# Top-2 experts of three of four batches computed on routed slot tiles, the fourth batch dense

**Profiler page.** One profiled execution on the slowest core, in us unless ns is written; L12 is line 12 of the kernel. 1 busy time (PEld: TensorE's weight loads), 2 busy tenths in 40 slices (PEclk: granted clock), 3 DMA queues, 4 the chain that ended last, 5 costly groups with the idle time before them and its releaser, 6 DMA issues.

```text
span 444.5 us, 7123 instructions; the slowest of 8 cores (434.3 to 444.5 us)
## 1 busy us (share of the span) xinstructions
PE 341.5 (77%) x2900; PEld 262.7 (59%) x2900; DVE 257.3 (58%) x693; ACT 144.6 (33%) x194; POOL 86.9 (20%) x127
## 2 busy tenths in 40 slices
PE   4849898788167996673889888478719999988995
PEld 4526676557145753362567677355518886787685
DVE  0443796545249334675596366849905657857843
ACT  1574211441002254423035730113341247322410
POOL 2655234732002123211110210800000010000000
PEclk9968999868658689687789989879967999999998
DMA  7000000009710000006000000420050000000000
GB/s 188 19 1 0 2 2 3 24 1 256 174 28 0 5 13 1 0 14 57 1 4 2 1 1 0 51 22 12 14 59 1 1 4 14 0 1 1 13 0 13
DMA packets 11101, 11.20 MB, mean 25 GB/s; under 512 B 892, under 2 KB 10300, under 8 KB 10812
## 3 DMA queue, kind: packets, MB, share of 16 engines
q1 hardware_dynamic: 11068, 10.74, 12.2%
HBM read 6.97 MB, written 0.52 MB: 17 GB/s over the span
## 4 chain that ended last, share of the span: by engine, by line
PE 48%; DVE 23%; DMA 8%; SPq 8%; ACT 5%; POOL 4%; issue 3%; POOLq 0%; DVEq 0%; ACTq 0%
PE ps L504 46%; DMA Qst_attn<-parts_attn 5%; DVE hx L1194 5%; SPq L474 4%; SPq L472 4%; DVE nmax_attn L1103 3%; DMA arena<-arena 2%; DMA k_proj<-in_k_proj 1%; ACT pT_attn L1320 1%; DVE arena L938 1%; DVE arena L982 1%; POOL arena L1446 1%; POOL fc2s L1446 1%; DVE arena L981 1%; DMA Qst_attn<-mT_attn 1%
## 5 line engine op out<-in xcount | busy, mean ns | idle before, releaser
L504 PE MATMUL ps<-arena 64*64 64x64 f32 (+11 forms) x890 | 57.0, 265 | 13.5 <-DMA arena<-arena 9.1
L1194 DVE TENSOR_SCALAR hx<-ps,fc1bs 128x256 f32<-128x256 f32 x128 | 55.1, 478 | 17.4 <-PE ps L504 17.2
L504 PE MATMUL ps<-fc2s,hx 128*128 128x128 f32 x512 | 64.2, 282 | 0.0
L504 PEld LDWEIGHTS ps<-fc2s,hx 128*128 128x128 f32 x512 | 61.9, 198 | 0.4 <-issue 0.2
L504 PEld LDWEIGHTS ps<-arena 64*64 64x64 f32 (+5 forms) x890 | 40.1, 149 | 26.5 <-issue 10.8
L504 PE MATMUL ps<-nx2T_attn,fc1s 128*128 128x256 f32 x192 | 52.8, 418 | 1.8 <-DVE hx L1194 1.2
L1353 ACT ACTIVATE hx<-hx 128x1024 f32<-128x1024 f32 x32 | 33.6, 1055 | 34.3 <-DVE hx L1194 34.2
L504 PEld LDWEIGHTS ps<-nx2T_attn,fc1s 128*128 128x128 f32 x192 | 37.2, 207 | 11.2 <-DVE hx L1194 5.5
L1206 DVE SCALAR_TENSOR_TENSOR acc<-ps,gatesm,acc 128x128 f32<-128x128 f32 x64 | 21.8, 348 | 31.4 <-PE ps L504 31.1
L1103 DVE TENSOR_REDUCE nmax_attn<-ps 128x2 f32<-128x512 f32 (+1 forms) x36 | 23.0, 681 | 22.6 <-PE ps L504 22.6
L504 PE MATMUL ps<-Kst_attn,Qst_attn 96*128 96x128 bf16 (+1 forms) x96 | 15.3, 274 | 26.3 <-DMA Qst_attn<-parts_attn 23.5
(11 more groups left out here) (312 smaller groups left out, 551.5 us busy)
## 6 DMA issues: line engine op xcount, KB each, us to landing
fc1s<-in_fc SPq DMA_DIRECT2D x1, 2048.0 KB, 9.8
fc2s<-in_fc SPq DMA_DIRECT2D x1, 2048.0 KB, 16.2
Qst_attn<-parts_attn SPq DMA_DIRECT2D x18, 64.0 KB
Kst_attn<-parts_attn SPq DMA_DIRECT2D x18, 64.0 KB
arena<-arena SPq DMA_DIRECT2D x12, 64.0 KB
k_gates<-in_k_gates SPq DMA_DIRECT2D x1, 517.0 KB, 6.3
out_dram<-xo SPq DMA_DIRECT2D x4, 128.0 KB, 1.8
arena<-in_x_T SPq DMA_DIRECT2D x3, 128.0 KB, 2.0
```

The source lines that it names most:

```text
L504: return nc.tensor.matmul(o, l, r, start=start, stop=stop, skip_group_check=onto)
L1194: last = V.tensor_scalar(hx[:, e, f, :], bank[6 + (u + 1) % 2][:, k * N:(k + 1) * N], fc1bs[:, e * FC + f:e * FC + f + 1], None, ALU.add)
```

**Starting point.**

| | before |
|---|---|
| median of 3 runs | 444.1 us (443.48 to 468.2) |
| profiled execution, time | 446.26 us |
| its span, slowest core | 444.5 us (cores 434.3 to 444.5) |
| TensorE busy | 341.5 us (77%), 2900 matmuls |
| VectorE busy | 257.3 us (58%) |
| ScalarE busy | 144.6 us (33%) |
| GpSimd busy | 86.9 us (20%) |
| DMA | 11.20 MB, mean 25 GB/s |

**Reference program.**

```python
x = _layernorm(x + attn_ref(x))          # gated slot attention, batch by batch: a scan over 256 tokens
# the second layer, shapes of one core: x is [4, 256, 128]
nx = _layernorm(x, ln1_w, ln1_b)
x = x + _causal_attention(nx, Wqkv, bqkv, Wo, bo)          # 16 heads of 8
nx2 = _layernorm(x, ln2_w, ln2_b)
gate_logits = nx2 @ gate_W                                  # 8 experts
topk_vals, topk_idx = jax.lax.top_k(gate_logits, 2)
gate_w = jax.nn.softmax(topk_vals, axis=-1)
dense_gates = jnp.sum(jax.nn.one_hot(topk_idx, 8) * gate_w[..., None], axis=-2)
for e in range(8):
    h = jax.nn.gelu(jnp.einsum('bsd,fd->bsf', nx2, fc1_w[e]) + fc1_b[e], approximate=False)   # 512 wide
    y = jnp.einsum('bsf,df->bsd', h, fc2_w[e]) + fc2_b[e]
    moe_out = moe_out + y * dense_gates[..., e:e + 1]
x = _layernorm(x1 + (x + moe_out))       # x1 is this layer's input
```

**Change tried.** For batches 0 to 2 (six tiles of 128 tokens, two experts for each token) the dense `up` and `down` go. Once batch 2 is gated, `plan` counts how many tokens each expert has and gives each token two slots; expert e owns slot tile e, and what exceeds 128 tokens of an expert goes to 11 further tiles, whose expert is known only at run time. Pool scatters the normalised tokens to the slots in DRAM (`send`, 12 indirect DMAs), SyncE loads each slot tile back (`ld`), TensorE transposes it (`xt`), and `up`, `gelu` and `down` work on 128 slots and one expert. The weights of the 11 further tiles come by indirect DMA into a ring of four (`wl`). Each result is stored in DRAM, Pool gathers two rows for each token (`get`, 12 indirect DMAs), and VectorE adds them with their gates (`cmb`). Batch 3 stays dense; its `up` and `down` units are now mixed, with the results of `down` in banks 3 and 5. The slots are cleared by one DMA early on. Batches 0, 1 and 2 keep their normalised tokens and their gating in buffers of their own, gating has extra small VectorE steps that record the choices, some semaphores are merged, W steps fall from 48 to 29, and the whole order is a new one.

```diff
--- before.py
+++ after.py
+SB = B - 1
+ST = SB * T
+STATIC = NE
+DYNAMIC = (2 * SB * N - NE) // 128
+SLOT_TILES = STATIC + DYNAMIC
+WROW = 2 * F + FC
+RING = 4
...
+B3.s5 B3.s6 B3.s7 B3.s8 E0.send1 E0.send2 E0.send3 E0.ld0 E0.send4 B3.av1 B3.s9 B3.s10 B3.av2 E0.ld1 E0.xt0 E0.up0
+E0.send5 E0.xt1 B3.s11 E0.ld2 E0.xt2 E0.ld3 E0.ld4 E0.send6 E0.send7 E0.ld5 E0.up1 E0.send8 E0.send9 E0.send10
+E0.gelu0 B3.av3 E0.gelu1 E0.gelu2 E0.xt3 E0.ld6 E0.up2 E0.down0 E0.xt4 E0.ld7 E0.down1 E0.up3 E0.xt5 E0.ld8 E0.gelu3
...
+E0.get5 E0.get6 E0.get7 E0.down15 E0.xt18 E0.gelu17 E0.down16 E0.up18 B3.gt E0.gelu18 E0.down17 E0.get8 E0.down18
+B3.btwo M3.up0 E0.get9 E0.get10 M3.up1 M3.gelu0 M3.up2 M3.up3 M3.gelu1 M3.down0 M3.down1 M3.up4 M3.up5 M3.gelu2
+M3.down2 M3.down3 M3.up6 M3.up7 M3.gelu3 M3.down4 M3.down5 M3.up8 M3.up9 M3.gelu4 M3.down6 M3.down7 M3.up10 E0.get11
+E0.cmb0 M0.end0 M0.end1 M3.up11 M3.gelu5 M3.down8 M3.down9 E0.cmb1 M1.end0 M3.up12 M1.end1 E0.cmb2 M3.up13 M3.gelu6
+M3.down10 M3.down11 M3.up14 M2.end0 M3.up15 M2.end1 M3.gelu7 M3.down12 M3.down13 M3.down14 M3.down15 M3.end0 M3.end1
...
+            def ld(_, n):
+                if n == 0:
+                    sp.wait_ge(s_sent, 16 * 2 * ST)
+                if n >= 2:
+                    sp.wait_ge(s_xt_ps, n - 1)
+                sp.dma_start(xg[:, n % 2], x_slots[n * 128:(n + 1) * 128, :]).then_inc(s_slots_in[n % 2], 16)
+            def edown(_, n):
+                sp.wait_ge(s_ey_copied, n + 1)
+                sp.dma_start(y_slots[n * 128:(n + 1) * 128, :], ysb[:, n % 2]).then_inc(s_ey_stored[n % 2], 16)
...
+            sp.wait_ge(s_gsa_filled, N_GSA_FILLED)
+            sp.dma_start(x_slots.rearrange("(n p) d -> p n d", p=128), zeros[:].unsqueeze(1).broadcast_to([128, SLOT_TILES, 128]))\
+                .then_inc(s_slots_cleared, 16)
...
+            def plan(_):
+                pe.wait_ge(s_chosen_ready, SB)
+                mm(bank[6][:, 0:(ST + 1) * NE], earlier[:], chosen[:].rearrange("p t e -> p (t e)"), True, False)
+                mm(bank[6][:, 0:(ST + 1) * NE], ones[:], so_far[:, 0:ST + 1, :].rearrange("p t e -> p (t e)"), False, True)\
+                    .then_inc(s_rank_ps, 1)
...
+            def xt(_, n):
+                pe.wait_ge(s_slots_in[n % 2], 16 * (n // 2 + 1))
+                if n == 0:
+                    pe.wait_ge(s_b2_ready, nth(SB - 1))
+                else:
+                    pe.wait_ge(s_slotT_ready, n)
+                nc.tensor.transpose(bank[4][:, 0:128], xg[:, n % 2], ident[:]).then_inc(s_xt_ps, 1)
+            def eup(_, n):
+                pe.wait_ge(s_slotT_ready, n + 1)
+                if n == 0:
+                    pe.wait_ge(s_plan_ready, 2)
+                    pe.wait_ge(s_expert_consts_in, 16 * N_EXPERT_CONSTS)
+                if n >= 2:
+                    pe.wait_ge(s_h_raw, n - 1)
+                if n < STATIC:
+                    w = fc1s[:, n, :]
+                else:
+                    j = n - STATIC
+                    w = wring[:, j % RING, 0:F]
+                    pe.wait_ge(s_weights_in[j % RING], 16 * (j // RING + 1))
+                for f in range(FC):
+                    last = mm(bank[6 + n % 2][:, f * 128:(f + 1) * 128], w[:, f * 128:(f + 1) * 128], xgT[:, n % 2])
+                last.then_inc(s_f1_ps, 1)
+            def edown(_, n):
+                pe.wait_ge(s_h_ready, n + 1)
+                if n >= 2:
+                    pe.wait_ge(s_ey_copied, n - 1)
+                w = fc2s[:, n] if n < STATIC else wring[:, (n - STATIC) % RING, F:2 * F].rearrange("p (f n) -> p f n", f=FC)
+                for f in range(FC):
+                    last = mm(bank[3 + 2 * (n % 2)][:, 0:128], eh[:, n % 2, f, :], w[:, f, :], f == 0, f == FC - 1)
+                last.then_inc(s_y_ps, 1)
...
+            def plan(_):
+                dve.wait_ge(s_rank_ps, 1)
+                rank = bank[6][:, 0:ST * NE].rearrange("p (t e) -> p t e", e=NE)
+                count = bank[6][:, ST * NE:(ST + 1) * NE]
+                levels = SB * T - 1
+                own(V.tensor_tensor(over, count.unsqueeze(2).broadcast_to([128, NE, levels]),
+                                    full128[:].unsqueeze(1).broadcast_to([128, NE, levels]), ALU.is_gt))
+                own(V.tensor_reduce(novf, over, AX_X, ALU.add))
...
+                V.tensor_copy(slots, slotk).then_inc(s_plan_ready, 1)
+                own(V.tensor_tensor(passed, upto[:, NE:2 * NE].unsqueeze(1).broadcast_to([128, DYNAMIC, NE]),
+                                    tile_at[:].unsqueeze(2).broadcast_to([128, DYNAMIC, NE]), ALU.is_le))
+                own(V.tensor_reduce(expert, passed, AX_X, ALU.add))
+                own(V.tensor_scalar(expert, expert, NE - 1.0, 128.0, ALU.min, ALU.mult))
+                V.tensor_scalar(wrow, expert, row[:, 0:1], None, ALU.add).then_inc(s_plan_ready, 1)
+            def xt(_, n):
+                dve.wait_ge(s_xt_ps, n + 1)
+                if n >= 2:
+                    dve.wait_ge(s_f1_ps, n - 1)
+                V.tensor_scalar(xgT[:, n % 2], bank[4][:, 0:128], ln2c[:, 0:1], ln2c[:, 1:2], ALU.mult, ALU.add)\
+                    .then_inc(s_slotT_ready, 1)
+            def eup(_, n):
+                dve.wait_ge(s_f1_ps, n + 1)
+                if n == 0:
+                    dve.wait_ge(s_expert_consts_in, 16 * N_EXPERT_CONSTS)
+                if n >= 2:
+                    dve.wait_ge(s_y_ps, n - 1)
+                if n < STATIC:
+                    b1 = fc1bs[:, n * FC:(n + 1) * FC]
+                else:
+                    j = n - STATIC
+                    dve.wait_ge(s_weights_in[j % RING], 16 * (j // RING + 1))
+                    b1 = wring[:, j % RING, 2 * F:2 * F + FC]
+                V.tensor_tensor(eh[:, n % 2], bank[6 + n % 2].rearrange("p (f n) -> p f n", f=FC),
+                                b1.unsqueeze(2).broadcast_to([128, FC, 128]), ALU.add).then_inc(s_h_raw, 1)
+            def cmb(_, b):
+                dve.wait_ge(s_got, 16 * 2 * ST)
+                for k in range(2):
+                    for t in range(T):
+                        last = V.scalar_tensor_tensor(x1[:, b, t], got[:, k, T * b + t], gate01[:, T * b + t, k:k + 1], x1[:, b, t],
+                                                      ALU.mult, ALU.add)
+                    own(last)
 
...
+            def egelu(_, n):
+                act.wait_ge(s_h_raw, n + 1)
+                h = eh[:, n % 2].rearrange("p f n -> p (f n)")
+                X.activation(h, h, ACT.Gelu).then_inc(s_h_ready, 1)
+            def edown(_, n):
+                act.wait_ge(s_y_ps, n + 1)
+                if n >= 2:
+                    act.wait_ge(s_ey_stored[n % 2], 16 * (n // 2))
+                X.activation(ysb[:, n % 2], bank[3 + 2 * (n % 2)][:, 0:128], ACT.Copy).then_inc(s_ey_copied, 1)
...
+            def send(_, i):
+                t, k = divmod(i, 2)
+                if i == 0:
+                    pool.wait_ge(s_plan_ready, 1)
+                    pool.wait_ge(s_nh2_ready, SB)
+                    pool.wait_ge(s_slots_cleared, 16)
+                P.indirect_dma_start(out=x_slots, out_offset=bass.IndirectOffsetOnAxis(ap=slots[:, k * ST + t:k * ST + t + 1], axis=0),
+                                     in_=nh2[:, t, :], in_offset=None).then_inc(s_sent, 16)
+            def wl(_, j):
+                if j == 0:
+                    pool.wait_ge(s_plan_ready, 2)
+                if j >= RING:
+                    pool.wait_ge(s_y_ps, STATIC + j - RING + 1)
+                P.indirect_dma_start(out=wring[:, j % RING, :], out_offset=None, in_=w_rows,
+                                     in_offset=bass.IndirectOffsetOnAxis(ap=wrow[:, j:j + 1], axis=0))\
+                    .then_inc(s_weights_in[j % RING], 16)
+            def get(_, i):
+                t, k = divmod(i, 2)
+                if i == 0:
+                    for r in range(2):
+                        pool.wait_ge(s_ey_stored[r], 16 * len(range(r, SLOT_TILES, 2)))
+                P.indirect_dma_start(out=got[:, k, t, :], out_offset=None, in_=y_slots,
+                                     in_offset=bass.IndirectOffsetOnAxis(ap=slots[:, k * ST + t:k * ST + t + 1], axis=0))\
+                    .then_inc(s_got, 16)
```

More of the change, by code:

```diff
@@ L76 @@
[L76 to L85, removed]
@@ new lines @@
+A3.r1 B1.pr2 A3.ov0 A3.ov1 B1.nh2 A3.og B1.lg B1.gate B1.gt B1.btwo B2.x1c A3.ot B2.nht A3.pr B2.pqk A3.x1 W0.w22
+B3.x1c B3.nht W0.w23 B3.pqk B2.sc0 W0.w24 B2.sc1 B2.sc2 B2.sc3 B2.sc4 B2.sc5 B2.sc6 B2.sc7 B2.sc8 B2.sc9 B2.sc10
+B2.sc11 B2.mt B2.s0 B2.s1 B2.s2 B2.s3 B2.s4 W0.w25 B2.av0 B2.s5 B2.s6 B2.s7 B2.s8 B2.av1 B2.s9 B2.s10 B2.av2 B2.s11
+B3.sc0 B2.av3 B2.tr0 B2.tr1 B3.sc1 B3.sc2 B2.at B3.sc3 B2.pr2 W0.w26 B3.sc4 W0.w27 B3.sc5 W0.w28 B2.nh2 B3.sc6 B2.lg
+B3.sc7 B2.gate B2.gt B2.btwo E0.plan E0.send0 B3.sc8 B3.sc9 B3.sc10 B3.sc11 B3.mt B3.s0 B3.s1 B3.s2 B3.s3 B3.s4 B3.av0
@@ L145, in build @@
         w2qk, w2v, w2o = ka["w2_qk"].rearrange("p (j n) -> p j n", j=2), ka["w2_v"], ka["w2_o"]
```

(81 more changed lines are left out.)

267 lines of the change are left out of this document (135 added, 132 removed).

**Predicted.** TensorE was taken as the bound around 333 to 371 us and nearly so at the end. Gating at 322, plan, scatters and first load to 348, slots 53 to 401, dense batch 3 33 and ends 3: 437 us, range 420 to 457.

**Effect.** The edit cost 3.5% of the run time.

The changed kernel took 458.48 us (median of 4, 456.71 to 463.25) against 444.65 us before: a ratio of 1.035, 95% interval [1.020, 1.051]. The profiled execution took 456.71 us. The ratio leaves out slow executions, of which one of the kernel before, at 468.2 us, is an example. The mean over the cores hides what matters: in every execution of the changed kernel the median core of one die ended 9 to 16 us after that of the other, while before both dies ended together (438.6 and 438.4 us).

The account below looks back on a forecast made before the run.

Parts of the forecast that it names:

- gathers hide behind it, and the ends cost 3: End of the kernel: token gathers run behind dense batch 3's matmuls at no cost; the ends add 3 us.
- Gating of batch 2 earlier, at 320 us: Before the third gating: 38 us of expert matmuls gained, 12 from batch 3's probabilities moved; 370 to 320, 322 with bookkeeping.
- Plan and scatters: Behind the third gating: plan 6 us, twelve scatters 16, last landing and first slot load 4; slots start near 348.
- attention hides in this: Between gating and first slot tile: batch 3's attention runs during plan and scatters, up to about 348 us.
- Nineteen slot tiles at 2.7 us, from 348 to 401 us: Slot stage: nineteen expert tiles, with batch 3's rest between, take 53 us and end at 401.
- Dense batch 3 and the ends in 36 us: After the slots: dense batch 3 takes 33 us with little TensorE idling against 46 before, ends 3; finish at 437.
- the sign: Whole kernel: faster by over 2% had chance 0.45, within 2% 0.32, slower 0.23.
- The rival I named: Scatters over 2 us each, slot tiles 3.5 us; slots end near 425, kernel 460 us; no own chance, slower 0.23.
- 54 us of TensorE time: Expert matmuls of batches 0 to 2: 48 tiles become 19, about 100 us become 46 with slot transposes.

**Why the prediction was wrong.**

**The main cause.** The kernel was forecast at 437 us and took 458.5. It is slower because, during and right behind Pool's indirect DMAs, the compute engines of the four cores of one die wait for nothing that the trace shows: stretches without any work of 2 to 8 us in sum behind the scatters and weight gathers, and up to 6 us behind the token gathers, with shorter waits around these. From the last slot store to the end such a core takes 49 to 52 us, a core of the other die 41. The slowest core of the changed kernel was one of those four in every execution. With the 35 transfers as plain DMAs of the same sizes, issued by SyncE, the kernel took 442.4 us against 457.8 for the unedited one on the same chip. Issued as plain DMAs by Pool, in the same places, it took 439.65 us, 1.5% under the kernel before (interval 0.4 to 2.6%); that was on a chip where the unedited kernel did not run. With everything plain but the token gathers it took 447.9 us, and one die stood still only behind those gathers; with only the token gathers plain, by SyncE, 449.3 us against 458.5 on the same chip. The list of token rows is not the cause, since neighbouring rows took 458.5 us just the same. How an indirect transfer stops other engines, and why on one die only (cores 0 to 3 on at least two chips, 4 to 7 on a third), was not found. Nor is it known whether the recording of the trace takes part: records of semaphore updates are missing on exactly the cores that stall, and every time here comes from an execution in which each core's span was recorded.

**The steps that failed.** On core 1, the slowest, the slots ended at 402.6 us in place of 401, and the end took 52.3 us in place of 36. So the term that failed is the last one, "gathers hide behind it, and the ends cost 3": the effect of the indirect transfers on the other engines stood in it at nothing. Of the 16 us too few, 11.5 are this effect and 5 stand on the other die too. The slot term was near only because errors in it cancelled, as told below.

**Gating of batch 2 earlier, at 320 us: right.** 38 us of expert matmuls off the path and 12 us of batch 3's attention moved behind were to bring it from 370 to 320; it came at 315 on the same core. That core was the latest one before; the median core went from 364 to 314, so what was won is the 50 us that were forecast. The mechanism was not quite as told: the attention steps got slower meanwhile. With no expert matmuls between them they ran at a mean granted clock of 0.76 to 0.78 instead of 0.88, and the same 890 small matmuls took 67.4 us in place of 57.0. With three more such groups, 17 us of the missing fall of TensorE's time (22 us fell, 54 were counted as removed) are attention work that takes longer; the other 15 us were not traced.

**Plan and scatters: right.** The plan was to take 6 us and twelve scatters 16, by a guess of 1.3 us each, twice SyncE's issue distance of 0.65 us. Measured on core 4: the first scatter 6.7 us behind the gating, scatters from 321.6 to 335.8 us, 1.29 us apart, and the first slot load issued at 338.0. A shorter scatter phase gains nothing, as batch 3's attention holds TensorE meanwhile ("attention hides in this"): without weight loads the last slot store of core 4 came at 385.2 us with Pool's indirect scatters, and at 385.4 with SyncE's plain ones, which end some 10 us sooner. The Trainium skill, page "SBUF — State Buffer", section "SBUF: two separate sides", warns that a 2-port perf-mode operation of VectorE keeps GpSimd from writing a DMA's descriptors. No run here shows that: once the first scatter was out (1.5 us), core 4's stood 1.26 to 1.27 us apart, both while VectorE worked, until 326.3 us, and while it idled behind that.

**Nineteen slot tiles at 2.7 us, from 348 to 401 us: near in its end by luck, with one missing term inside.** The last store of a slot tile was at 397.9 us on core 4 and 402.6 on core 1. On core 4 the first slot load landed at 341.9 us, 6 us sooner than the sum had it, and from there to the last store it took 56 us in place of 53. From first to last store a tile took (397.9 - 356.9) / 18 = 2.3 us. And 12 us of the kernel's time are the loads of 5.8 MB of weights, which the sum had at nothing: with the weight loads left out the kernel took 445.9 us in place of 457.8, both dies gained, and core 4 needed 46 us from first landing to last store. The wait that they lengthen is that for the slot loads of 64 KB: on core 4 the first and the third took 3.9 and 6.6 us to land beside four weight tiles, and 1.8 us each without them. The Trainium skill, page "DMA: Bandwidth & Descriptors", section "Anatomy of one DMA — SWDGE (gpsimd) path", fits 2.0 us plus the bytes at 436 GB/s; for a weight tile that is an estimate of 3.2 us. The trace had 4.4 to 7.8 us on core 4, median 5.4, with up to four such tiles under way at once, so the measurement decides. The tile time I had assumed was high enough, and the start late enough, to hide this omission.

**Dense batch 3 and the ends in 36 us: wrong, the step that decides the sign.** From the last slot store to the end the unaffected die, whose cores do not stall, took 40.8 us: 5 us more than I gave. That the gathers, the additions of their rows and the ends of three batches fall between batch 3's units is a likely reason that no run tested. The affected die took 50 to 52 us, and with the token gathers issued by SyncE, as plain DMAs, 40.5 us. I had written that the gathers hide behind the matmuls: their transfers do, their effect on the other engines doesn't.

**The rival I named** gave 460 us by scatters over 2 us and 3.5 us a slot tile. The time came near it, the mechanism did not occur: a scatter took 1.29 us, and a slot tile 2.3 us from store to store, or 2.9 us from the first landing on.

**Where 54 us of TensorE time went.** The median core won 50 us ahead of batch 2's gating, by the removal of expert matmuls there (73.5 us on core 4) and by attention moved behind. Behind the gating, core 4 of the unaffected die lost 50: 74 us from gating to end before and 124 after, of which 22 are plan and scatters, some 60 the slots until the last store, and 41 the rest. So the unaffected die stands at 437.7 us against 438.4 before: nothing won, even where nothing stalled. What the removed matmuls gave went into the serial stage behind the gating. With neither weight loads nor indirect transfers of tokens the kernel took 432.5 us, 3% under the kernel before (interval 2 to 4%): in this order the 54 us are worth no more than some 13 us of the end.

**What to carry to other kernels.**

Work that partly fills another stage's waits is worth less than its length when it is removed, and a sparse version that can only start when the last decision is made puts a serial stage at the end: add up what then stands behind that point before counting matmuls. Price each group of indirect transfers by a run that makes them plain, with the same sizes on the same engine, and look at every core: a cost on one die alone is invisible on the others and still sets the metric. Weight tiles that are loaded beside small latency-bound loads delay these: here they cost 12 us in all, and with the first four started earlier, as plain DMAs by SyncE, 8 us were left.

**What the runs showed of the hardware.**

- During and right behind Pool's indirect DMAs TensorE, VectorE and ScalarE stood still together for 2 to 8 us in sum on the four cores of one die, on at least three chips. Behind plain DMAs from Pool (0.54 us each, against 0.95 us for an indirect one) or SyncE they did not, on the chips where these ran.
- It takes more than scatters: with no indirect weight gathers behind them the stretches there were at most 2.0 us, with them 2.2 to 8.4 us. The token gathers alone caused theirs (2.6 to 6.5 us where they are over 1.5 us).
- The last stage of such a core can be late with no such stretch at all: 46.2 us in place of 41 on core 2 when no weights were loaded. There the loss lies in short waits alone.
- On the affected cores fewer semaphore updates stand in the trace (2,862 to 3,048 against 3,402 to 3,414), so releasers named "remote" there are partly missing records. The loss goes with the stall: with only the token gathers indirect 3,251 to 3,271 against 3,407 to 3,408, and with all transfers plain 3,406 to 3,414 on every core. Whether the recording of the trace takes part in the stall wasn't tried.
